# A feed-forward output as three fp16 products, with the hidden activations split by ScalarE and VectorE

## The chip, the cores and the metric

The kernel runs on all 8 cores of one Trainium2 chip. Cores 2b and 2b + 1 both compute image b, and each of the two keeps one half of the output's channels. The metric is the device time in microseconds of the slowest core. Each core has five engines that run their own instruction queues in order and hand work to each other by semaphores: TensorE (PE; PEld is its weight load), VectorE (DVE), ScalarE (ACT), GpSimd (POOL) and SyncE (SP), which issues most DMAs.

## The reference

A batch of 4 images of 128 channels and 64x64 pixels goes through a windowed attention with a residual, and then, as 4096 tokens of 128 features, through a token layer and a spectral layer. Cut to what matters here:

```python
def _L1_attn_ref(x, theta, phi_ffn, w1, b1, w2, b2, gamma1, beta1, gamma2, beta2):
    attn = _quantum_attn(x, theta)                 # products of cosines, per 8 features
    x1 = _layernorm(x + attn, gamma1, beta1)
    q = jnp.cos(phi_ffn) * jnp.cos(x1[..., :8])    # 8 numbers per token
    h = jax.nn.relu(jnp.einsum('bsq,fq->bsf', q, w1) + b1)    # 2048 hidden values
    ffn = jnp.einsum('bsf,ef->bse', h, w2) + b2               # back to 128
    return _layernorm(x1 + ffn, gamma2, beta2)

x = x + windowed_attention(group_norm(x), Wq, Wk, Wv, rel_h, rel_w)   # 7x7, 8 heads
t = tokens(x)
t = t + _L1_attn_ref(_ln_t(t), ...)
t = t + spectral_layer(_ln_t(t), ...)              # Fourier filters and channel mixing
```

The change concerns `ffn = einsum(h, w2)`, and with it how `h` and `w2` are stored.

## The kernel before

`prepare` loads and reorders the small tensors: the projections of the attention, the masks, and the weights of the feed-forward layer. It turns `w2` into `w2T` (fp32, 16 tiles of 128x128) through PSUM and ScalarE, splits `w1` and `b1` into three bf16 parts and stacks them as `w1s`.

`strips` is a software pipeline over 8 strips of 8 pixel rows (512 tokens). Step i does four things at once: the attention of strip i (`att`), the first half of the token layer of strip i-1 (`mid`), the feed-forward of strip i-2 (`ffn`), and the last norms and the output of strip i-3 (`fin`). So steps 2 to 7 hold feed-forward work, and three drain steps (8, 9, 10; `pe_drain`, `act_drain`, `dve_drain`) finish strips 5, 6 and 7. In steps 0 and 1 the class `Filters` also prepares the spectral layer in slots.

A step begins with the keys of the strip (`pe_keys`, L458) and the projections (`pe_project`, L473 to L504). Then come ten units u = 0 to 9. The order of the instructions in a unit is written out by hand, for each engine on its own. TensorE's order in a unit is:

```python
pe_scores(u)            # 16 matmuls, banks psS0 to psS3
pe_turn(u - 1, 0)       # 4 transposes of the probabilities, bank psT
pe_hidden(2u)           # one matmul of 512 columns, bank psH
pe_output(...)          # OUT_LATE (strip i-3) and the first of OUT_EARLY
pe_turn(u - 1, 1)
pe_hidden(2u + 1)
pe_output(...)          # the second of OUT_EARLY
pe_values(u - 2)        # 32 small matmuls, bank psO
```

`pe_output(f)` multiplies one hidden tile of 128x512 by a 128x128 tile of `w2T` in four matmuls, into bank psF (L604); it is called for 16 values of f per strip. `OUT_EARLY = {4: (0,), 5: (1, 2), 6: (3, 4), 7: (5,), 8: (6, 7)}` and `OUT_LATE = {0: (13,), 1: (14,), 2: (15,)}` say in which unit each stands, and f = 8 to 12 stand in `pe_project` of the next step. There is one bank for the hidden values, psH: `pe_hidden` waits until `act_relu` (L747) has read the tile before it.

ScalarE's order in a unit is: copy of the first transposes (`act_pt`, L713), relu of tile 2u, copy of the second transposes, four exponentials of unit u (`act_exp`, L705), relu of tile 2u + 1. VectorE's order is: `dve_max(u)` (L834, four instructions that read the scores out of PSUM and take their maxima), and behind it in unit 0 `dve_mid3`, in 1 `dve_mid4`, in 3 `dve_out` and `dve_fin1` (L909, reads psF) and `dve_mid4c`, in 4 `dve_keep_x1b`, `dve_mid5` and `dve_keep_x1`, in 5 `dve_out` and `dve_fin2`, in 6 `dve_fin2b`, in 7 `dve_out` and `dve_fin3`, in 8 the rest. `dve_out` in units 3, 5, 7 and 9 waits for `pe_values` of the same unit, which is the last thing TensorE does there. GpSimd copies windows and residuals and takes the roots of the norms.

After the strips come `spectrum`, `channel_mix` (whose matmuls, L1679, are fp16 with 128 moving columns) and `inverse`.

## Time and profile before

| | |
|---|---|
| median of 3 runs | 1003.59 us (994.87 to 1007.81) |
| the profiled execution, its own time | 1006.76 us |
| its span, slowest core (core 7) | 1005.0 us |
| spans of the 8 cores | 987.6 to 1005.0 us |
| mean granted TensorE clock of the cores | 0.866 to 0.881 |
| busy on core 7 | PE 83%, DVE 64%, ACT 56%, POOL 37% |

The profile is of one execution on the slowest core. A busy share is an average over stages with different limits. A duration of a matmul is that of one instruction with its fill; how fast a series goes is read from the starts. One fp32 matmul of the program is two instructions in the trace, so one call of `pe_output` is 8 instructions. [...]

### The profile page before, as it was taken

What the parts mean: (1) busy time and instruction counts of PE and PEld (TensorE: products, weight loads), DVE (VectorE), ACT (ScalarE), POOL (GpSimd) and SP (SyncE); (2) the same over time, 40 slices, a digit from 0 to 9 for tenths busy, and PEclk for the clock granted to TensorE, in tenths of its full rate; (3) what the DMA queues carried; (4) which work ended last, traced back from release to release, by engine and by line L of the source; (5) the groups of instructions that cost most, each with busy time, mean ns of one, the idle gap of its engine ahead of it and who ended that gap; (6) DMA issues with size and microseconds to landing.
All of it is one profiled execution on the core that took longest, in us unless ns stands there. A gap on an engine that the chain in (4) does not pass through costs nothing. (4 is left out here: it accounts for less than half of the span.)

```text
span 1005.0 us, 25533 instructions; the slowest of 8 cores (987.6 to 1005.0 us)
## 1 busy us (share of the span) xinstructions
PE 831.6 (83%) x10080; PEld 675.7 (67%) x10080; DVE 642.1 (64%) x2204; ACT 565.1 (56%) x1283; POOL 373.8 (37%) x455
## 2 busy tenths in 40 slices
PE   1688978899889899898898986935989898989854
PEld 1466855656768668567686664735888888888854
DVE  4357493342555456564564475552999999999982
ACT  2254456466484784764837635303777877777740
POOL 3110030020104004022040031320799999999980
PEclk9965755759999899898997677977999999999996
DMA  6251140000000001001000000006200000000002
GB/s 150 85 133 44 43 65 6 2 11 2 1 2 23 7 3 27 2 2 27 3 17 1 2 17 0 17 22 158 80 12 9 11 9 10 10 9 10 8 13 48
DMA packets 45048, 27.62 MB, mean 27 GB/s; under 512 B 31344, under 2 KB 40704, under 8 KB 44416
## 3 DMA queue, kind: packets, MB, share of 16 engines
q1 hardware_dynamic: 41936, 25.18, 11.1%
q8 instruction: 80, 1.31, 0.6%
q10 hardware_dynamic: 2992, 0.80, 0.4%
q14 instruction: 40, 0.33, 0.1%
HBM read 19.10 MB, written 4.78 MB: 24 GB/s over the span
## 5 line engine op out<-in xcount | busy, mean ns | idle before, releaser
L1830 DVE SCALAR_TENSOR_TENSOR cm_A<-cm_ring,s_V,cm_A 128x256 f32<-128x256 f32 x336 | 160.3, 477 | 0.7
L834 DVE CUSTOM_DVE_ANT_0 st_Sm<-st_psS,k_mask 128x196 f32<-128x196 f32 x256 | 77.1, 357 | 130.0 <-PE st_psS L520 119.5
L604 PE MATMUL st_psF<-k_w2T,st_h 128*128 128x128 f32 x1024 | 154.9, 303 | 0.5 <-DVE st_late L909 0.5
L1830 DVE SCALAR_TENSOR_TENSOR cm_B<-cm_ring,s_V,cm_B 128x256 f32<-128x256 f32 x320 | 152.5, 477 | 0.0
L604 PEld LDWEIGHTS st_psF<-k_w2T,st_h 128*128 128x128 f32 x1024 | 135.1, 208 | 20.2 <-issue 18.3
L713 ACT COPY st_PT<-st_psT 98x512 f32<-98x512 f32 x128 | 74.9, 585 | 112.2 <-PE st_psT L537 112.1
L537 PE MATMUL st_psT<-k_ident,st_Pr 128*98 128x128 f32 x512 | 104.1, 339 | 28.7 <-ACT st_PT L713 25.4
L1886 POOL TENSOR_TENSOR cm_PA<-cm_PA,cm_ZA 128x512 f32<-128x512 f32 x80 | 102.0, 1275 | 47.9 <-ACT cm_ZB L1767 47.9
L1679 PE MATMUL cm_ring<-s_mhl,cm_X1hi 128*128 128x128 f16 (+1 forms) x1152 | 102.6, 218 | 14.7 <-DVE cm_B L1830 13.6
L1679 PE MATMUL cm_ring<-s_mhl,cm_X0hi 128*128 128x128 f16 (+1 forms) x1152 | 101.9, 218 | 12.0 <-DVE cm_B L1830 11.1
L537 PEld LDWEIGHTS st_psT<-k_ident,st_Pr 128*98 128x98 f32 x512 | 67.1, 155 | 64.3 <-issue 51.4
L1767 ACT ACTIVATE cm_ZA<-cm_ring,s_V 128x256 f32<-128x256 f32 x160 | 76.5, 478 | 47.5 <-PE cm_ring L1679 47.5
L1886 POOL TENSOR_TENSOR cm_PB<-cm_PB,cm_ZB 128x512 f32<-128x512 f32 x80 | 102.4, 1280 | 0.0
L1679 PEld LDWEIGHTS cm_ring<-s_mhl,cm_X1hi 128*128 128x128 f16 x1152 | 85.8, 98 | 23.5 <-DVE cm_B L1830 22.2
L1679 PEld LDWEIGHTS cm_ring<-s_mhl,cm_X0hi 128*128 128x128 f16 x1152 | 86.4, 98 | 19.5 <-DVE cm_B L1830 18.3
L1679 PE MATMUL cm_ring<-s_mhl,cm_X1lo 128*128 128x128 f16 (+1 forms) x576 | 97.8, 218 | 0.0
L705 ACT ACTIVATE st_Pr<-st_Sm,st_nmax 128x196 f32<-128x196 f32 x256 | 96.7, 451 | 1.7 <-DVE st_nmax L834 1.6
L1679 PE MATMUL cm_ring<-s_mhl,cm_X0lo 128*128 128x128 f16 (+1 forms) x576 | 97.5, 218 | 0.0
L552 PEld LDWEIGHTS st_psO<-st_V,st_PT 98*64 98x64 f32 x2048 | 81.3, 162 | 18.5 <-issue 16.3
L747 ACT ACTIVATE st_h<-st_psH 128x512 f32<-128x512 f32 x128 | 75.8, 592 | 31.2 <-PE st_psH L591 31.1
L552 PE MATMUL st_psO<-st_V,st_PT 98*64 98x17 f32 x2048 | 87.7, 230 | 0.0
L1042 POOL TENSOR_SCALAR st_vf<-st_mvf 128x4 f32<-128x4 f32 x16 | 3.8, 237 | 210.4 <-DVE st_mvf L802 210.4
(318 smaller groups left out, 1515.3 us busy)
## 6 DMA issues: line engine op xcount, KB each, us to landing
pr_x<-in_x_dram SPq DMA_DIRECT2D x4, 512.0 KB, 8.3
st_strip<-in_x_dram SPq DMA_DIRECT2D x8, 256.0 KB, 3.1
s_f<-table_f SPq DMA_DIRECT2D x1, 2048.0 KB, 11.6
st_h<-in_L_ffn_M_phi_plus_dram SPq DMA_DIRECT2D x16, 128.0 KB, 3.4
st_h<-n_L_ffn_M_phi_minus_dram SPq DMA_DIRECT2D x16, 128.0 KB, 3.6
u_dram<-st_uhl SPq DMA_DIRECT2D x64, 32.0 KB
fw_u<-u_dram SPq DMA_DIRECT2D x8, 256.0 KB, 5.0
s_f2g<-table_f SPq DMA_DIRECT2D x1, 2048.0 KB, 13.4
```

The source lines that it names most:

```text
L537: mm = pe.transpose(psT[0:HALF, (2 * n + hf) * P:(2 * n + hf + 1) * P], Pr[u % 2][:, 2 * part + n, HALF * hf:HALF * hf + HALF], pers["iden ...
L552: mm = pe.matmul(psO[64 * q:64 * q + 64, (HC + 1) * g:(HC + 1) * (g + 1)], PT[s][:, 2 * j + hf, 64 * q:64 * q + 64], V[:, 2 * (2 * r + q) ...
L604: mm = pe.matmul(psF[:, r * P:(r + 1) * P], h[:, f, r * P:(r + 1) * P], tok["w2T"][:, f, :], start=(f == 0 and r == 0), stop=(f == FT - 1) ...
L705: ins = act.activation(Pr[s][:, j, :], Sm[s][:, j, :], ACT.Exp, scale=-1.0, bias=nmax[s][:, j:j + 1])
L713: act.copy(PT[u % 2][:, 4 * part:4 * part + 4, :].rearrange("p w c -> p (w c)"), psT[0:HALF, :])\
L747: act.activation(h[:, 2 * u + n, :], psH[:], ACT.Relu).then_inc(S[("relu_even", "relu_odd")[n]], 1)
L834: ins = v.tensor_tensor_reduce(Sm[s][:, j, :], psS[j][:, 0:KEYS], pers["mask"][:], -1.0, 3.0e38, ALU.add, ALU.min, nmax[s][:, j:j + 1])
L1042: ch.link(pool.tensor_scalar(vv[:, 0], mv[:, :, 1], 1e-5, None, ALU.add))
L1679: mm = pe.matmul(out[:, 2 * q + v, 0:EH * n], X[blk % 2][hx][:, q ^ r, v].rearrange("d j b -> d (j b)"), mhl[:, hm, r, k:k + n, :].rearran ...
L1767: ins = act.activation(t[:, i, :].rearrange("p (s e) -> p s e", s=4), term(ring[g % NRING][:], i), ACT.Copy, scale=V[:, v, r, blk, k + i:k ...
L1830: v.scalar_tensor_tensor(out=sums(s), in0=term(z, i), scalar=value, in1=so_far, op0=ALU.mult, op1=ALU.add).then_inc(d_summed, 1)
L1886: pool.tensor_tensor(s[:], s[:], z[:], ALU.add).then_inc(p_summed, 1)
```

## The change

- `h` becomes two fp16 tiles per hidden tile, a high and a low half (`h[:, 0, f]`, `h[:, 1, f]`), and `w2T` two fp16 tiles (high, low). `w1` and `b1` are first scaled per hidden unit by a bound, so that `h` fits in fp16, and `w2` is scaled by the same bound and by its own maximum; `h_gain` undoes both when psF is read.
- `pe_output` does three fp16 products instead of one fp32 product: high x high, high x low, low x high; 12 matmuls instead of 4.
- In steps 2 to 7 ScalarE writes relu(psH) as fp16 (the high half), and then VectorE reads the same bank and writes max(psH, 0) - high as fp16 (`dve_low`). The next `pe_hidden` waits for `h_lo` instead of the relu.
- VectorE's lows stand behind `dve_max` by `LOW_AT`: 0 in unit 0, then 2u - 1 and 2u in unit u, 15 in unit 8.
- In the drain steps the hidden tiles go round the four psS banks (`split=True`); ScalarE writes the high half and an fp32 copy, and GpSimd subtracts (`pool_low`) and writes the low half. GpSimd's drain is ordered by hand in `pool_drain`.
- The preparation of the feed-forward weights leaves `prepare` and goes, as `FeedForwardWeights`, into step 0 of the strips: the loads of `w1` and `b1` at its start, the turn of `w2` through psF and psH behind the projections, a chain on VectorE ahead of its first `dve_max` (`dve_first`), the turn of the `w1` stack in units 1 to 4, and the split of `w2` in unit 4.
- `h_hi`, `h_lo`, some shared buffers, and an extra wait of `Filters` on the split of `w2` go with it.

```diff
+        LOW_AT = [[f for f in (2 * u - 1, 2 * u) if 0 <= f < FT] for u in range(10)]
...
-        def pe_hidden(pe, k, u, n):
-            if n:
-                pe.wait_ge(S["relu_even"], 8 * k + u + 1)
-            elif u:
-                pe.wait_ge(S["relu_odd"], 8 * k + u)
+        def pe_hidden(pe, k, u, n, split=False):
+            if split:
+                f = 2 * u + n
+                pe.wait_ge(S["qt_copied"], k + 1)
+                if k == NSTRIP - 2 and f < 4:
+                    pe.wait_ge(S["scores_read"], 16 * NSTRIP)
+                else:
+                    at = FT * (k - NSTRIP + 2) + f - 4
+                    pe.wait_ge(S[("relu_even", "relu_odd")[f % 2]], at // 2 + 1)
+                pe.matmul(psS[f % 4][:], tok["w1s"][:, P * f:P * f + P], tok["qT"][:], start=True, stop=True)\
+                    .then_inc(S["h_ready"], 1)
+                return
+            f = 2 * u + n
+            if f:
+                pe.wait_ge(S["h_lo"], FT * k + f)
...
-            pe.wait_ge(S[("relu_even", "relu_odd")[f % 2]], 8 * k + f // 2 + 1)
+            pe.wait_ge(S["h_lo"], FT * k + f + 1)
             for r in range(NPAIR):
-                mm = pe.matmul(psF[:, r * P:(r + 1) * P], h[:, f, r * P:(r + 1) * P], tok["w2T"][:, f, :], ...)
+                for m, (hh, hw) in enumerate(((0, 0), (0, 1), (1, 0))):
+                    mm = pe.matmul(psF[:, r * P:(r + 1) * P], h[:, hh, f, r * P:(r + 1) * P], tok["w2T"][:, hw, f, :], ...)
...
+            bank = psS[f % 4] if split else psH
+            act.activation(h[:, 0, f, :], bank[:], ACT.Relu).then_inc(S["h_hi"], 1)
+            if split:
+                act.wait_ge(S["h_lo"], FT * k + f + 1 - NFULL)
+                act.activation(h_full[(FT * k + f) % NFULL], bank[:], ACT.Relu).then_inc(S[("relu_even", "relu_odd")[n]], 1)
...
+        def dve_low(v, k, f):
+            v.wait_ge(S["h_hi"], FT * k + f + 1)
+            v.scalar_tensor_tensor(out=h[:, 1, f, :], in0=psH[:], scalar=0.0, in1=h[:, 0, f, :],
+                                   op0=ALU.max, op1=ALU.subtract).then_inc(S["h_lo"], 1)
...
             for u in range(10):
                 if att and u < 8:
                     dve_max(v, i, u)
+                if ffn:
+                    for f in LOW_AT[u]:
+                        dve_low(v, i - 2, f)
...
+        def pool_low(pool, k, f):
+            pool.wait_ge(S["h_hi"], FT * k + f + 1)
+            pool.wait_ge(S[("relu_even", "relu_odd")[f % 2]], 8 * (k - NSTRIP + 2) + f // 2 + 1)
+            pool.tensor_tensor(h[:, 1, f, :], h_full[(FT * k + f) % NFULL], h[:, 0, f, :], ALU.subtract).then_inc(S["h_lo"], 1)
...
+    def dve_first(self, v):
+        v.wait_ge(S["w1_in"], 32)
...
+        for n in range(4):
+            v.wait_ge(S["w2_turned"], n + 1)
+            v.tensor_tensor(self.w2h[:, 4 * n:4 * n + 4, :], self.banks[n % 2][:]..., self.bound[...]..., ALU.mult)\
+                .then_inc(S["w2_kept"], 1)
+        v.wait_ge(S["w2_kept"], 4)
+        v.tensor_reduce(self.mx[:, 0:1], self.w2h.rearrange("f k e -> f (k e)"), AX.X, ALU.max, apply_absolute_value=True)
...
+        if u == 4:
...
+            v.tensor_scalar(self.tok["w2T"][:, 0], self.w2h, mx[:, 2:3], None, ALU.mult).then_inc(S["split"], 1)
+            v.wait_ge(S["split"], 1)
+            v.scalar_tensor_tensor(out=self.tok["w2T"][:, 1], in0=self.w2h, scalar=mx[:, 2:3], in1=self.tok["w2T"][:, 0],
+                                   op0=ALU.mult, op1=ALU.subtract).then_inc(S["split"], 1)
```

## Rows read from the trace of the kernel before

**Rows 1.** The page, busy time of each engine: us (share of span) xinstructions

```profile
PE 831.6 (83%) x10080; PEld 675.7 (67%) x10080; DVE 642.1 (64%) x2204; ACT 565.1 (56%) x1283; POOL 373.8 (37%) x455
```

**Rows 2.** Windows: stretch, length, busy us (x) of PE PEld DVE ACT POOL, PEclk, DMA

```profile
121.00:176.00 55.00, 44.05 (x565) 30.26 (x564) 32.77 (x134) 31.79 (x67) 7.67 (x12) 0.56 0.20 33
...
195.00:246.00 51.00, 44.92 (x502) 30.55 (x501) 21.21 (x115) 35.56 (x76) 6.39 (x13) 0.77 0.02 7
...
399.00:446.00 47.00, 40.94 (x524) 29.92 (x523) 25.90 (x129) 34.62 (x74) 2.58 (x5) 0.93 0.01 2
...
532.00:588.00 56.00, 50.35 (x555) 36.31 (x553) 26.74 (x133) 34.78 (x74) 3.48 (x6) 0.76 0.01 1
```

**Rows 3.** Timeline of PE, step 6, first scores and next keys: start us, us

```profile
466.37 0.60 PE L520 MATMUL st_psS<-st_K,st_Q 32*64 32x196 f32 x16 [0.33 <-ACT st_V L689]
...
512.07 1.09 PE L458 MATMUL st_psS<-k_xpad,k_wk 128*128 128x490 f32 x2
```

**Rows 4.** Timeline of PE, a unit without an output and the next one's start

```profile
416.23 0.59 PE L520 MATMUL st_psS<-st_K,st_Q 32*64 32x196 f32 x16
...
417.33 0.39 PE L591 MATMUL st_psH<-k_qT,k_w1s 54*128 54x512 bf16 x1
...
419.03 1.13 PE L552 MATMUL st_psO<-st_V,st_PT 98*64 98x17 f32 x32
420.09 0.59 PE L520 MATMUL st_psS<-st_K,st_Q 32*64 32x196 f32 x16
```

**Rows 5.** Timeline of DVE from unit 2 into unit 4 of the same step

```profile
417.04 0.36 DVE L834 CUSTOM_DVE_ANT_0 st_Sm<-st_psS,k_mask 128x196 f32<-128x196 f32 x1 [5.87 <-PE st_psS L520]
...
418.17 0.08 DVE L834 DVE_READ_ACCUMULATOR2_ANT st_nmax<- 128x1 f32 x1
...
420.98 0.69 DVE L909 TENSOR_TENSOR st_late<-st_psF,st_late 128x512 f32<-128x512 f32 x1
...
422.86 0.36 DVE L834 CUSTOM_DVE_ANT_0 st_Sm<-st_psS,k_mask 128x196 f32<-128x196 f32 x1
```

**Rows 6.** Timelines of ACT and PE, hand-overs of psH in the drain

```profile
645.76 0.39 PE L591 MATMUL st_psH<-k_qT,k_w1s 54*128 54x512 bf16 x1
...
646.19 0.60 ACT L747 ACTIVATE st_h<-st_psH 128x512 f32<-128x512 f32 x1 [2.24 <-PE st_psH L591]
...
646.84 0.39 PE L591 MATMUL st_psH<-k_qT,k_w1s 54*128 54x512 bf16 x1 [0.69 <-ACT st_h L747]
```

**Rows 7.** Timeline of PE, the last outputs, and fp16 matmuls of the channel mixing

```profile
650.53 10.98 PE L604 MATMUL st_psF<-k_w2T,st_h 128*128 128x128 f32 x96
...
762.09 0.28 PE L1679 MATMUL cm_ring<-s_mhl,cm_X1hi 128*128 128x128 f16 x2
...
762.26 0.28 PE L1679 MATMUL cm_ring<-s_mhl,cm_X1hi 128*128 128x128 f16 x2
```

**Rows 8.** Timeline of PE, a unit at the low clock (step 7)

```profile
549.65 0.96 PE L520 MATMUL st_psS<-st_K,st_Q 32*64 32x196 f32 x16
550.54 1.09 PE L537 MATMUL st_psT<-k_ident,st_Pr 128*98 128x128 f32 x4
551.56 0.60 PE L591 MATMUL st_psH<-k_qT,k_w1s 54*128 54x512 bf16 x1
...
553.93 1.91 PE L552 MATMUL st_psO<-st_V,st_PT 98*64 98x17 f32 x32
555.77 0.96 PE L520 MATMUL st_psS<-st_K,st_Q 32*64 32x196 f32 x16
```

**Rows 9.** Timelines of DVE and POOL, a norm alone and with GpSimd at work

```profile
626.16 1.12 DVE L809 TENSOR_SCALAR st_late<-st_late,st_mvf,st_vf 128x128 f32<-128x128 f32 x4 [1.47 <-POOL st_vf L1043]
...
632.25 2.38 DVE L809 TENSOR_SCALAR st_late<-st_late,st_mvf,st_vf 128x128 f32<-128x128 f32 x4 [1.47 <-POOL st_vf L1043]
...
632.19 1.04 POOL L1048 TENSOR_TENSOR st_late<-st_late,k_half 128x512 f32<-128x512 f32 x1
```

**Rows 10.** Source L1459: a long DVE operation, ns min/median/max

```profile
L1459 DVE SCALAR_TENSOR_TENSOR s_mhl<-st_h,fi_scale,s_mhl x1: 2617/2617/2617, 160.4 to 160.4; 128x2304 f16<-128x2304 f32 x1
```

More of the change, by code:

```diff
@@ L111, in prepare @@
         psG = ctx.enter_context(nc.psum_tensor("pr_psG", [P, 512], F32))
-        psW = [ctx.enter_context(nc.psum_tensor(f"tw_ps{n}", [P, 4, P], F32)) for n in range(6)]
         XLOADS, STATS = 4, 8
@@ L378, in strips @@
         t0, t0m, t0g = (sb("st_" + n, [P, NPAIR, P]) for n in ("t0", "t0m", "t0g"))
-        n0, arg, turns, c, x1 = (sb("st_" + n, [P, NPAIR, P]) for n in ("n0", "arg", "turns", "c", "x1"))
+        early = sb("st_early", [P, 5, STOK])
+        n0, arg, turns, c, x1 = (early[:, n].rearrange("p (r c) -> p r c", r=NPAIR) for n in range(5))
         late = sb("st_late", [P, 5, STOK])
@@ L465, in pe_project @@
             if ffn:
-                wait(pe, "relu_odd", 8 * (i - 2))
+                wait(pe, "h_lo", FT * (i - 2))
             if i in (1, 2):
@@ new lines, in pool_keep_mid, with pool_mid_root, pool_fin_root, pool_step @@
+        def pool_keep_mid(pool, k):
+            wait(pool, "sin_in", 2 * k)
+            pool.wait_ge(S["t0_ready"], 4 * (k + 1))
+            pool_copy(pool, t0m[:], t0[:]).then_inc(S["t0_kept"], 1)
+        def pool_mid_root(pool, ch, k, n):
+            pool_root(pool, ch, "mid", mvm, vm, 2 * k + n + 1)
+        def pool_fin_root(pool, ch, k, n):
+            pool_root(pool, ch, "fin", mvf, vf, 2 * k + n + 1)
+        def pool_step(pool, roots, i, mid=True, ffn=True, fin=True, more=True):
+            pool_windows(pool, i)
@@ L1067, in pool_step @@
             if mid:
-                wait(pool, "sin_in", 2 * (i - 1))
-                pool.wait_ge(S["t0_ready"], 4 * i)
-                pool_copy(pool, t0m[:], t0[:]).then_inc(S["t0_kept"], 1)
-                pool_root(pool, roots, "mid", mvm, vm, 2 * i - 1)
-                pool_root(pool, roots, "mid", mvm, vm, 2 * i)
+                pool_keep_mid(pool, i - 1)
+                pool_mid_root(pool, roots, i - 1, 0)
+            for u in range(10):
+                if mid and u == 1:
+                    pool_mid_root(pool, roots, i - 1, 1)
+                if fin and u == 5:
+                    pool_fin_root(pool, roots, i - 3, 0)
+                if fin and u == 8:
+                    pool_fin_root(pool, roots, i - 3, 1)
@@ L1073, in pool_step, with pool_lows, pool_drain @@
             if fin:
-                pool_root(pool, roots, "fin", mvf, vf, 2 * (i - 3) + 1)
-                pool_root(pool, roots, "fin", mvf, vf, 2 * (i - 3) + 2)
                 pool_choose(pool, i - 3)
+        def pool_lows(pool, k, fs):
+            for f in fs:
+                pool_low(pool, k, f)
+        def pool_drain(pool, roots):
+            a, b, c = NSTRIP - 3, NSTRIP - 2, NSTRIP - 1
+            pool_keep_fin(pool, a)
+            pool_keep_ffn(pool, b)
+            pool_keep_mid(pool, c)
+            pool_mid_root(pool, roots, c, 0)
+            pool_lows(pool, b, range(0, 9))
+            pool_mid_root(pool, roots, c, 1)
+            pool_lows(pool, b, range(9, FT))
+            pool_fin_root(pool, roots, a, 0)
+            pool_lows(pool, c, range(0, 4))
+            pool_choose(pool, a)
+            pool_lows(pool, c, range(4, 6))
+            pool_fin_root(pool, roots, a, 1)
+            pool_lows(pool, c, range(6, 10))
+            pool_keep_fin(pool, b)
+            pool_keep_ffn(pool, c)
+            pool_fin_root(pool, roots, b, 0)
+            pool_lows(pool, c, range(10, 14))
+            pool_choose(pool, b)
+            pool_lows(pool, c, range(14, FT))
+            pool_fin_root(pool, roots, b, 1)
+            pool_keep_fin(pool, c)
+            pool_fin_root(pool, roots, c, 0)
+            pool_choose(pool, c)
+            pool_fin_root(pool, roots, c, 1)
@@ L1095, in _ @@
             sp_load(sp, 0)
+            weights.load(sp, w1, b1)
             filters.load(sp, *spectral)
@@ L1134, in _ @@
             pool.wait_ge(S["one"], 1)
-            run(pool, lambda eng, i, **parts: pool_step(eng, roots, i, **parts), lambda eng, i, **parts: pool_step(eng, roots, i, att=False, more=False, **parts))
+            run(pool, lambda eng, i, **parts: pool_step(eng, roots, i, **parts), lambda eng, i, **parts: None)
+            pool_drain(pool, roots)
 KF = 16
```

211 lines of the change are left out of this document (140 added, 71 removed).

## The prediction

> **What bounds the kernel now.** I read the page's busy line first: TensorE is the busiest engine at 83% of the span, VectorE stands at 64% and ScalarE at 56% [rows 1]. A kernel like that invites a change that takes work from TensorE and gives it to VectorE, but a share of the span does not say what a unit of a strip waits for. So I then read windows by stage, and after them the timelines of the engines inside one unit. In a full step TensorE is busy 40.9 of 47 us at a clock of 0.93 [rows 2], and a unit without an output matmul is 3.86 us from one start of the scores to the next (416.23 to 420.09) [rows 4]. TensorE goes through such a unit with hardly a gap; VectorE takes the maxima and is idle for some 2 us behind them [rows 5]. The reader should see that TensorE's in-order queue is the bound, and that nothing in the queue before now waits for the VectorE work of its own unit. The stretch of units is 45.7 us in a full step (466.37 to 512.07); for the first feed-forward step I read it as 50 us and for the last as 55.5 us, each a little less than its window of 51 and 56 us, at a clock of 0.77 and 0.76 [rows 2, 3].
>
> **What the products save.** 96 fp32 instructions take 10.98 us and are 12 calls of the output, so one call is 0.915 us. Three fp16 matmuls of the same 128 columns start 0.17 us after the three before them (762.09 to 762.26), so 12 of them take 0.67 us [rows 7]. That is 0.245 us a call, 31 us over 128 calls at the high clock, if TensorE's own work is the limit where they stand. I count 6 us of it for certain, for the 25 calls in the projections, which are dense and don't wait for VectorE. The calls in the units are in the layout below.
>
> **What the new wait costs.** psH is a single bank. Before, the next hidden matmul starts 0.05 us after the relu of the tile before it [rows 6]. Now it starts after VectorE's low half. The operation isn't in the trace; the nearest row is the addition out of psF at 0.69 us for the same 128x512 [rows 5]. It could be as short as 0.45 us or as long as 0.8 us; I take 0.69, since it too reads one PSUM bank and one SBUF tile.
>
> Now I lay out one unit, with the start of its scores at 0. The maxima start at 0.81 and take 1.13 us until the next operation can start (417.04 to 418.17) [rows 4, 5]. Behind them in VectorE's queue stands the low half of tile 2u - 1, which ends at 2.63. The hidden matmul of tile 2u waits for it and starts at 2.68. TensorE is through with the scores and the first transposes at 1.1 us (416.23 to 417.33) [rows 4], and then it stands still for 1.6 us, with everything of its queue behind it. The hidden matmul hands over to the relu after 0.43 us (645.76 to 646.19), the relu takes 0.60 [rows 6], I allow 0.10 until VectorE starts, the low half takes 0.69, TensorE follows after 0.05: the second hidden matmul starts at 4.54. It holds TensorE for some 0.32, an output behind it takes 0.67, and the values 1.06 (419.03 to 420.09) [rows 4, 7]. The unit is 5.9 us long with no output or one, and 6.6 us with two; today one without an output is 3.86 us.
>
> Three units have more in VectorE's queue ahead of their maxima. In unit 1 `dve_mid3` (nine operations, some 3 us) now starts only behind the low half of tile 0, which waits for a relu that stands behind a table load, a copy and the exponentials of unit 0 in ScalarE's queue: unit 0 becomes 5.5 us and unit 1 6.7. In unit 4 the maxima start 2.77 us after the scores (420.09 to 422.86) [rows 4, 5] because `dve_out` waits for the values of unit 3. That was hidden; now both hidden matmuls are behind it and the unit is 7.9 us. Units 5 and 6 become 7.4 and 7.9 us by the same kind of waits. With 5.9 us for units 2, 3 and 7, and 3.5 us for unit 8, the stretch is 56.6 us, 10.9 us more than before, all at the high clock.
>
> **What the clock makes of it.** [...] Steps 1 and 2 run their units at a mean of 0.56 and 0.77 although TensorE is busy 44.1 of 55 us and 44.9 of 51 us [rows 2]. In step 7 the low clock held through whole units: scores at 549.65 and 555.77, with matmuls back to back between [rows 8]. New units have fewer output columns and idle 1.6 to 2.5 us each, so they look more like those of steps 1 and 2 than like those of the full step. At the low clock I take the scores at 0.89, a set of transposes at 1.02, a hidden matmul at 0.54 (its 0.60 less what the next one covers), the values at 1.84 [rows 8] and an output at 1.34 (twice 0.67). The same layout then gives 7.5 us for a unit without an output, 8.3 with one, 9.65 with two, 9.9 and 10.5 for units 4 and 6, and 74.1 us for the stretch. I take the share of the low clock as two thirds: 0.56 and 0.77 as mean clocks mean 88% and 46% at the low level, and the middle is 67%. That gives 68.3 us for a full step.
>
> [...]
>
> **The sum.** Steps 3 to 6: 4 x (68.3 - 45.7) = 90 us. Step 7: 68.3 - 55.5 = 13 us. Step 2 has no work of a finished strip, so its units come to 70.6 us at the low clock and 54 at the high, 65 in the mixture: 15 us more than 50. Projections: 6 us saved, and about 5 us lost because they now begin at the low clock: -1. Step 0 gets the split of `w2` on VectorE in unit 4: two operations of 2048 elements, each at most 2048/2304 of 2.62 us [rows 10], so 4.6 us together; idle time of VectorE could cover all of it, so 0 to 4.6, taken as 3.5, since the longer of them is of the row's own kind. The start: `prepare` ends some 4 us earlier without the stack, and the new chain (four turns of `w2` in TensorE's queue, each pair waiting for VectorE, and a reduction over 2048 elements ahead of the first maxima) takes about as much: 0, with -4 and +4 as bounds. One DMA of `b1` in 4-byte pieces is in that chain; nothing in the trace has that form, and it is within those bounds only if it lands in a few us.
>
> The drain: the hidden tiles get four banks, but each low half is now a GpSimd operation of 1.04 us [rows 9], 32 in a row with the roots and copies between, and ScalarE makes two passes over each tile. By laying GpSimd's queue out I get the last output about 8 us earlier than before. Against it stands what the rows show when both engines work: four VectorE operations of a norm took 2.38 us with GpSimd's multiplication beside them, where the same four at 626.16 took 1.12 [rows 9]. In the drain GpSimd would be busy almost always beside VectorE's long chain. I take 0 for the drain, with -8 and +10 as ends.
>
> [...]
>
> Together: 90 + 13 + 15 - 1 + 3.5 + 0 = 120.5 us on the profiled execution's 1006.8 us (a span of 1005.0 and 1.8 around it), 1127 us. That execution lies 3 us above the median of the runs (1003.6), so the forecast is 1124 us.
>
> **The rivals.** *The clock stays high.* [...] Then steps 3 to 6 cost 4 x 10.9, step 7 1.1 and step 2 4 us, together 49; less 6 in the projections and 8 in the drain, plus 3.5: 39 us, some 1045. For it: a full step today keeps the high clock for most of its length, with some waits in it. Against it: new units are idle for 30 to 40% of their time.
>
> *All units at the low clock, and the drain at its bad end.* 4 x 28.4 + 18.6 + 20.6 + 1.4 + 4.6 + 10 = 169 us, some 1172.
>
> *The products pay (the other side).* If VectorE's low half and its hand-overs were covered by other TensorE work, the 31 us of products (34 at the clock granted) and 8 us of the drain would come off: about 965 us. This is one mechanism, the place where the hidden matmul stands in TensorE's queue; it decides as soon as a unit stays under what it takes today (3.86 us without an output) [rows 4]. The queue order speaks against it: the second hidden matmul can't start before 4.5 us.
>
> *The change doesn't do what it says.* If the 12 fp16 matmuls went at the pace of their weight loads and not at 56 ns, an output would cost more than 0.915 us. L1679 has a new weight load for each matmul too, and keeps the pace [rows 7], so I give this little; it would add to the main case.
>
> **How the numbers follow.** The main case, a mixture of clocks, 1085 to 1165: 0.62. The high clock, around 1045: 0.20. All low with a bad drain, or slow fp16 matmuls, above 1165: 0.10. The products pay, below 983: 0.04. Half of the wait is covered and the gains nearly balance it, within 2%: 0.04. Under 2% this kernel's runs can't tell a change from none. The predicted time is 1124 us; the range from 1045 to 1170 takes in the rival with the high clock and the bounds of the unknown costs. Chances: faster 0.04, same 0.04, slower 0.92.
>
> **What would show it.** In the units of the profile after: a start of the scores every 5.9 us or more; TensorE idle ahead of the hidden matmul, released by VectorE and no longer by the relu; one `dve_low` of about 0.69 us; windows of the units with a clock of 0.6 to 0.75; output groups 0.67 us long where the clock is high; the drain about as long as now. I would be wrong if the low half were much shorter than 0.69, if TensorE's clock stayed above 0.9 in the units, or if the first step waited long for `w1` and `b1`.

## The result and the profile after

The changed kernel takes 1146.37 us (median of 4 runs, 1144.42 to 1147.71), the kernel before 999.9 us on the same chip (median of 4, 994.87 to 1007.81): a ratio of 1.1455 with a 95% interval from 1.1367 to 1.1543. The forecast was 1124 us.

First the page of the slowest core after: busy time, and the granted clock in 40 slices. It answers to [rows 1].

```profile
PE 887.9 (78%) x10594; PEld 702.3 (61%) x10594; DVE 737.1 (64%) x2317; ACT 583.1 (51%) x1311; POOL 412.2 (36%) x487
...
PEclk9956656558757857656866865778579999999996
```

The products were to relieve TensorE, and its busy time rose by 56 us (831.6 to 887.9). The row of the clock tells why: over the strips (slices 3 to 25) it is mostly at 5 to 8 tenths, and a matmul then takes longer: the 16 instructions of one unit's scores 0.96 us at a clock of 0.50 (487.14, below), where they took 0.59 at 1.00 before [rows 4]. VectorE has 95 us more work and the same share. The windows by stage, which answer to [rows 2], say it for whole stretches (columns as there):

```profile
121.00:176.00 55.00, 44.69 (x568) 30.68 (x567) 34.59 (x138) 32.84 (x69) 7.80 (x12) 0.56 0.20 33
195.00:268.00 73.00, 57.69 (x551) 39.56 (x549) 31.64 (x131) 36.77 (x76) 6.39 (x13) 0.55 0.02 5
...
465.00:539.00 74.00, 58.58 (x570) 40.17 (x569) 37.12 (x149) 35.59 (x75) 3.56 (x6) 0.54 0.01 1
645.00:717.00 72.00, 54.94 (x604) 38.57 (x602) 37.49 (x154) 35.83 (x75) 3.96 (x7) 0.62 0.01 1
```

Step 1, which has no feed-forward work, is as it was. From step 2 on each stretch of units is 15 to 27 us longer; where step 5 had a clock of 0.93 it has 0.54. Windows of the kernel before over the unit of [rows 4] and over that of [rows 8] have the two levels that such values lie between, 1.00 and 0.50:

```profile
416.23:420.09 3.86, 3.41 (x61) 2.23 (x58) 1.22 (x8) 3.08 (x8) 0.00 (x0) 1.00 0.00 0
549.65:555.77 6.12, 5.89 (x60) 3.64 (x58) 1.22 (x8) 3.61 (x9) 0.00 (x0) 0.50 0.02 4
```

Of the 240 quarter microseconds from 532 to 592 there, 118 are at 1.00 and 117 at 0.50. TensorE's timeline of step 5 begins and ends so (answers to [rows 3]; 72.6 us from one row to the other, where it was 45.7 in step 6 before):

```profile
465.72 0.60 PE L499 MATMUL st_psS<-st_K,st_Q 32*64 32x196 f32 x16 [0.33 <-ACT st_V L680]
...
538.35 1.09 PE L434 MATMUL st_psS<-k_xpad,k_wk 128*128 128x490 f32 x2
```

One unit of it, which answers to [rows 4, 8], for TensorE:

```profile
487.14 0.96 PE L499 MATMUL st_psS<-st_K,st_Q 32*64 32x196 f32 x16
488.03 1.09 PE L516 MATMUL st_psT<-k_ident,st_Pr 128*98 128x128 f32 x4
490.19 0.61 PE L579 MATMUL st_psH<-k_qT,k_w1s 54*128 54x512 bf16 x1 [1.07 <-DVE st_h L914]
490.73 1.09 PE L516 MATMUL st_psT<-k_ident,st_Pr 128*98 128x128 f32 x4
492.22 0.60 PE L579 MATMUL st_psH<-k_qT,k_w1s 54*128 54x512 bf16 x1 [0.40 <-DVE st_h L914]
492.75 1.91 PE L531 MATMUL st_psO<-st_V,st_PT 98*64 98x17 f32 x32
494.60 0.96 PE L499 MATMUL st_psS<-st_K,st_Q 32*64 32x196 f32 x16
```

and for VectorE and ScalarE (answers to [rows 5, 6]):

```profile
489.17 0.36 DVE L832 CUSTOM_DVE_ANT_0 st_Sm<-st_psS,k_mask 128x196 f32<-128x196 f32 x1
489.45 0.69 DVE L914 SCALAR_TENSOR_TENSOR st_h<-st_psH,st_h 128x512 f16<-128x512 f32 x1
491.47 0.69 DVE L914 SCALAR_TENSOR_TENSOR st_h<-st_psH,st_h 128x512 f16<-128x512 f32 x1 [1.33 <-ACT st_h L740]
```

```profile
490.84 0.60 ACT L740 ACTIVATE st_h<-st_psH 128x512 f16<-128x512 f32 x1 [1.09 <-PE st_psH L579]
```

Read it as a relay. The scores start at 487.14, the maxima run until 489.45, the low half behind them until 490.14, the hidden matmul starts at 490.19; its relu ends at 491.44, the second low half at 492.16, the second hidden matmul starts at 492.22. The unit is 7.46 us. The groups of the whole run give the sum: the low half ran 96 times for 689 ns, and the hidden matmul stood 96.0 us behind it.

```profile
L914 DVE SCALAR_TENSOR_TENSOR st_h<-st_psH,st_h 128x512 f16<-128x512 f32 x96 | 66.1, 689 | 68.7 <-ACT st_h L740 68.6
...
L579 PE MATMUL st_psH<-k_qT,k_w1s 54*128 54x512 bf16 x96 | 54.0, 562 | 96.0 <-DVE st_h L914 96.0
```

The products do what they say where the clock is high: one call of the output takes 0.68 us of TensorE in the projections (453.01 to 453.69, at 1.00), as [rows 7] had it for another fp16 series.

```profile
453.01 0.84 PE L593 MATMUL st_psF<-k_w2T,st_h 128*128 128x128 f16 x12
453.69 1.04 PE L449 MATMUL st_psH<-k_xpad,k_LB 128*128 128x32 f32 x8
```

L593 has 1536 instructions in the trace, 12 for each of the 128 calls. Before, the same calls of four fp32 matmuls had 1024, which is 8 a call and two for each matmul:

```profile
L604 PE MATMUL st_psF<-k_w2T,st_h 128*128 128x128 f32 x1024 | 154.9, 303 | 0.5 <-DVE st_late L909 0.5
```

The stages of the slowest core, each from one start of the keys to the next (L458 before, L434 after):

| stage | before, us | after, us | difference | forecast |
|---|---|---|---|---|
| start to first keys | 38.6 | 34.5 | -4.1 | 0 |
| step 0 | 63.8 | 69.8 | +6.0 | +3.5 |
| step 1 | 73.7 | 72.2 | -1.5 | 0 |
| step 2 | 70.3 | 91.6 | +21.3 | +15 |
| steps 3 to 6 | 265.7 | 358.7 | +93.0 | +90 |
| step 7, to the end of its values | 75.8 | 90.2 | +14.4 | +13 |
| drain, to the first matmul of the spectrum | 98.3 | 106.6 | +8.3 | 0 |
| the rest | 318.9 | 320.8 | +1.9 | 0 |

Together +139.3 us. The -1 us that was forecast for the projections is inside the steps of this table, and makes the 120.5 us of the forecast.

### The profile page after: what moved, and what is told of

Its sections match the earlier page's. It is cut to its first block and busy times, and to the rows that moved or that the text cites. A ratio compares the mean times of both kernels' runs of the same rounds, so it can differ in the third digit from the quotient of the medians.

```text
span 1144.4 us, 26810 instructions; the slowest of 8 cores (1136.5 to 1144.4 us)
## 1 busy us (share of the span) xinstructions
PE 887.9 (78%) x10594; PEld 702.3 (61%) x10594; DVE 737.1 (64%) x2317; ACT 583.1 (51%) x1311; POOL 412.2 (36%) x487
## 5 line engine op out<-in xcount | busy, mean ns | idle before, releaser
L593 PE MATMUL st_psF<-k_w2T,st_h 128*128 128x128 f16 x1536 | 144.2, 266 | 7.3 <-DVE st_late L907 7.3
L593 PEld LDWEIGHTS st_psF<-k_w2T,st_h 128*128 128x128 f16 x1536 | 124.5, 123 | 35.9 <-issue 26.3
L516 PE MATMUL st_psT<-k_ident,st_Pr 128*98 128x128 f32 x512 | 130.3, 404 | 14.5 <-ACT st_PT L704 13.7
L579 PE MATMUL st_psH<-k_qT,k_w1s 54*128 54x512 bf16 x96 | 54.0, 562 | 96.0 <-DVE st_h L914 96.0
L516 PEld LDWEIGHTS st_psT<-k_ident,st_Pr 128*98 128x98 f32 x512 | 81.5, 186 | 55.8 <-issue 44.1
L531 PEld LDWEIGHTS st_psO<-st_V,st_PT 98*64 98x64 f32 x2048 | 101.8, 197 | 21.8 <-issue 21.6
L914 DVE SCALAR_TENSOR_TENSOR st_h<-st_psH,st_h 128x512 f16<-128x512 f32 x96 | 66.1, 689 | 68.7 <-ACT st_h L740 68.6
L531 PE MATMUL st_psO<-st_V,st_PT 98*64 98x17 f32 x2048 | 108.4, 253 | 0.0
```

What stands on the lines that cost most here:

```text
L516: mm = pe.transpose(psT[0:HALF, (2 * n + hf) * P:(2 * n + hf + 1) * P], Pr[u % 2][:, 2 * part + n, HALF * hf:HALF * hf + HALF], pers["iden ...
L531: mm = pe.matmul(psO[64 * q:64 * q + 64, (HC + 1) * g:(HC + 1) * (g + 1)], PT[s][:, 2 * j + hf, 64 * q:64 * q + 64], V[:, 2 * (2 * r + q) ...
L579: pe.matmul(psH[:], tok["w1s"][:, P * f:P * f + P], tok["qT"][:], start=True, stop=True)\
L593: mm = pe.matmul(psF[:, r * P:(r + 1) * P], h[:, hh, f, r * P:(r + 1) * P], tok["w2T"][:, hw, f, :], start=(f == 0 and r == 0 and m == 0), ...
L914: v.scalar_tensor_tensor(out=h[:, 1, f, :], in0=psH[:], scalar=0.0, in1=h[:, 0, f, :], op0=ALU.max, op1=ALU.subtract).then_inc(S["h_lo"], 1)
```

## The experiments

Each was timed beside the kernel before on the same chip (medians of 1005 to 1008 us there, where it was 999.9 beside the changed kernel; against 1005.2 us the change is a ratio of 1.14). "Stretch" is the time from the first scores of a step to the next keys; the comparisons of it are for the slowest core of each run. An output is one call of `pe_output`, a cast a copy that rounds fp32 to fp16.

**The low half ahead of the maxima.**

```diff
 for u in range(10):
+    if ffn and 1 <= u <= 8: dve_low(v, i - 2, 2 * u - 1)
     if att and u < 8: dve_max(v, i, u)
-    if ffn:
-        for f in LOW_AT[u]: dve_low(v, i - 2, f)
+    if ffn and u < 8: dve_low(v, i - 2, 2 * u)
```

> The changed kernel, with one move in VectorE's queue: the low half of tile 2u-1 stands ahead of the maxima of unit u, and no longer behind them. All work and every wait stay. Hand-over theory (the units are long because the hidden matmul waits for a low half that stands behind the scores and the maxima): hidden matmul 2u no longer waits for the maxima of its own unit, a plain unit at the high clock comes to some 4.4 us, at the low clock to some 6, a full step's stretch of units falls from 72.6 to 50-60 us, the whole to 1040-1090 us, from 1146. VectorE's added work as such (66 us of low halves): nothing changes, 1135-1150. fp16 outputs with fewer columns keep the clock low whatever the waits: the clock of the units stays near 0.53 and the whole is 1090-1130.

Measured: 1091.8 us, ratio 1.0855 (1.0822 to 1.0889). The window of step 5:

```profile
436.80:497.60 60.80, 48.84 (x565) 34.22 (x565) 37.11 (x149) 34.35 (x73) 3.42 (x6) 0.69 0.01 2
```

60.8 us instead of 72.6, with the same operations and the same number of waits. VectorE is as busy as before (37.1), so its work as such is not the cause: 55 us (the difference of the two medians, with what the clock gave back) hung on the place in VectorE's queue of one 0.69 us operation a unit. The time lies just above the 1040 to 1090 that was expected and the stretches (59.3 to 64.0 us in steps 3 to 6) at or above the 50 to 60; the clock is 0.57 to 0.72 in the full steps. A plain unit at the high clock (0.99) is 4.91 us (unit 3 of step 5), not 4.4: the hidden matmuls still wait for VectorE there, 0.54 and 0.84 us.

**The wait without the products.** The kernel before, fp32 products and all:

```diff
+def dve_low(v, k, f):
+    v.wait_ge(S[("relu_even", "relu_odd")[f % 2]], 8 * k + f // 2 + 1)
+    v.scalar_tensor_tensor(out=junk[f % 2], in0=psH[:], scalar=0.0, in1=h[:, f, :],
+                           op0=ALU.max, op1=ALU.subtract).then_inc(S["h_lo"], 1)
 ...
-    pe.wait_ge(S["relu_even"], 8 * k + u + 1)      # pe_hidden; the odd tile likewise
+    pe.wait_ge(S["h_lo"], FT * k + 2 * u + 1)
```

> The kernel before with its fp32 products, and in steps 2 to 7 one VectorE operation for each hidden tile at the places of the change (max of the bank and 0 less h, into fp16 scratch that nothing reads), for which the next hidden matmul waits. The drain, step 0 and the start are those of before. Hand-over theory: the units lengthen as in the change although no product is changed, and the clock falls with them: stretch 70-80 us, clock in it 0.5-0.65, the whole 1110-1180 us. Fewer fp16 columns lower the clock: here no column is gone, so the clock stays near 0.9 and the stretch is that of the layout at the high clock, some 57 us: the whole 1040-1060. fp16 outputs as such are what costs: 1000 us, no change.

Measured: 1128.42 us, ratio 1.123 (1.1191 to 1.1268). Step 4's window and the two groups:

```profile
377.50:445.70 68.20, 51.77 (x521) 36.71 (x521) 35.45 (x139) 34.66 (x73) 2.53 (x4) 0.70 0.01 1
```

```profile
L601 PE MATMUL st_psH<-k_qT,k_w1s 54*128 54x512 bf16 x128 | 65.3, 510 | 109.6 <-DVE fi_phl L919 99.5 <-ACT st_h L757 8.8 <-ACT k_qT L729 1.4
...
L919 DVE SCALAR_TENSOR_TENSOR fi_phl<-st_psH,st_h 128x512 f16<-128x512 f32 x96 | 66.1, 689 | 67.3 <-ACT st_h L757 67.2
```

No product is changed, and most of the loss is there: 12.3 per cent, where the change has 14.0 over the same 1005.2 us. The hidden matmul stands 99.5 us behind the new operation (96.0 in the change), and the clock of the units falls from 0.93 to 0.70 to 0.77. The clock is a little better than in the change (0.53 to 0.63), where the outputs are shorter too; the stretch is 65.4 to 68.5 us instead of 69.0 to 72.6 (steps 3 to 6). The time is inside the expected 1110 to 1180; the stretch (70 to 80) and the clock (0.5 to 0.65) are both better than I wrote.

**The products without the wait.** The low half of `h` is left out in steps 2 to 7:

```diff
-    pe.wait_ge(S["h_lo"], FT * k + f)              # pe_hidden
+    pe.wait_ge(S["h_hi"], FT * k + f)
 ...
-    for m, (hh, hw) in enumerate(((0, 0), (0, 1), (1, 0))):
+    for m, (hh, hw) in enumerate(((0, 0), (0, 1), (int(k >= NSTRIP - 2), 0))):
 ...
-    for f in LOW_AT[u]: dve_low(v, i - 2, f)
```

> The changed kernel with no low half in steps 2 to 7: the hidden matmul waits for the relu alone, as before, and the output takes the high half a second time as its third product (the low half of h is left out in these steps, the count of matmuls is the same). Drain, start and split as changed. Hand-over theory: units of before, less 0.245 us an output; the clock high: stretch 42-46 us, the whole 970-1000 us (31 us of products off, 6 of step 0, 2 of the rest and 8 of the drain on, seen in the stages). Fewer columns lower the clock: stretch 55-65 us at a clock under 0.7, the whole 1040-1100. fp16 outputs as such: above 1050 too, with output groups longer than 0.7 us at the high clock.

Measured: 1016.96 us, ratio 1.0139 (1.0083 to 1.0195). I had expected 970 to 1000 by the hand-over theory: this was its miss. Steps 5 and 6 of the slowest core:

```profile
407.00:455.90 48.90, 42.87 (x565) 30.25 (x565) 27.26 (x138) 34.24 (x73) 3.97 (x7) 0.79 0.01 2
475.20:518.70 43.50, 37.00 (x564) 25.57 (x564) 25.56 (x124) 34.14 (x73) 2.53 (x4) 0.92 0.01 2
```

The two steps hold the same work. At a clock of 0.92 the stretch is 43.5 us, 2.2 less than the 45.7 before: that is what faster products are worth. But four of the five full steps run at 0.79 to 0.82 and take 47.7 to 48.9 (on six of the other cores all five do). So part of the rival holds: without any wait for VectorE's low half, the clock is lower in most steps than before, and the gain is gone. Over steps 2 to 7 the units are 2.5 us longer than before in sum (step 7 is 6.6 us shorter, step 2 4.0 us longer), and the drain adds 7.5 us.

**VectorE's work without the hand-over.** As the last, with `dve_low` back in its places but reading an SBUF tile (`in0=h_full[0]`, times 0; the low half is 0), and only the output waiting for it.

```diff
-    v.scalar_tensor_tensor(out=h[:, 1, f, :], in0=psH[:], scalar=0.0, in1=h[:, 0, f, :], op0=ALU.max, op1=ALU.subtract)
+    v.scalar_tensor_tensor(out=h[:, 1, f, :], in0=h_full[0], scalar=0.0, in1=h[:, 0, f, :], op0=ALU.mult, op1=ALU.mult)
```

> As the run with the products alone, and VectorE again does one operation for each tile at the places of the change, with the same shape of output, but out of SBUF (fp32 scratch times 0 times the high half, so the low half is left out: it is 0); the output waits for it, the hidden matmul does not. Hand-over theory: VectorE has room for 0.7 us twice a unit, so within 15 us of the run with the products alone, 975-1015 us. VectorE's added work as such: most of the loss comes back, 1080-1150. The operation out of SBUF may be shorter or longer than 0.69 us; its row will show it.

Measured: 1029.04 us, ratio 1.0222 (1.0178 to 1.0265), 12 us more than with the products alone.

```profile
L914 DVE SCALAR_TENSOR_TENSOR st_h<-fi_phis,st_h 128x512 f16<-128x512 f32 x96 | 64.7, 697 | 21.9 <-ACT st_h L740 21.7
```

65 us of work on VectorE (697 ns each), with the output waiting for it, cost 12 us. The 117 us between this run and the change are the hand-over and the clock behind it. The time is above the 975 to 1015 that I wrote, because the run that it builds on was; the 15 us over that run that I allowed held.

**Idle time filled.** The changed kernel, and ahead of the hidden matmuls TensorE multiplies a zero tile into psF (or writes unused columns of psO, in units 1 and 3):

```diff
+def pe_filler(pe, u, n, fin):
+    ...
+    for _ in range((10, 8)[n]):
+        pe.matmul(bank[:, 256:512], weights_, w2T_256_columns, start=start, stop=start)
```

> The changed kernel with idle TensorE time filled: in most units of steps 2 to 7, ahead of the first hidden matmul 10 and ahead of the second 8 fp16 matmuls of 256 columns (some 0.11 us each at the high clock), which add zero to psF while its group is open, or write unused columns of psO in units 1 and 3; no wait is taken away or added. Hand-over theory with the clock: the units were laid out as 5.9 us at the high clock and 7.5 us at the low, and the fillers lie in the waits, so the clock of the stretch rises from 0.53 to above 0.8 and the stretch falls from 72.6 to 58-66 us: the whole 1070-1110 us. If the clock does not hang on TensorE's idle time, or the low level is due to something else in the units, the fillers are work on top: the stretch 72-80 us, the whole 1146-1190.

Measured: ratio 1.0958 (1.0929 to 1.0988), some 1104 us (1102.15 and 1104.87), with a span of 1102.5 us in the profiled execution.

```profile
447.30:509.80 62.50, 51.76 (x691) 38.05 (x691) 34.92 (x136) 35.00 (x73) 2.53 (x4) 0.92 0.01 2
```

More work for the bound engine, and the kernel is 4% faster. The clock of the stretch of step 5 goes from 0.53 to 0.92, and 10 us of 72.6 go with it; over steps 3 to 7 it is 7.8 us a step in the mean. This splits the 26 us of step 5 roughly: 10 to the clock, and about 16 to the waits. The fillers hold some of these: units 1 and 4 are 8.2 and 10.7 us here and 7.5 and 9.9 in the change, in spite of the clock (0.86 and 0.68 here, 0.50 there). So the clock's share of step 5 is rather more than 10 us. Unit 3, without an output, is 5.87 us at a clock of 1.00, where the layout at the high clock had 5.9.

**Products alone, and only the two longest idle times filled.** The idle times are those at ScalarE's table loads (1.28 us each), ahead of hidden tile 1 in unit 0 (2.71 us) and ahead of the second transposes in unit 6 (2.09 us).

```diff
+    if ffn and u == 6: pe_filler(pe, 12)
     if att and 1 <= u <= 8: pe_turn(pe, i, u - 1, 1)
+    if fin and u == 0: pe_filler(pe, 12)
     if ffn and u < 8: pe_hidden(pe, i - 2, u, 1)
```

> The run with the products alone (low half of h left out in steps 2 to 7) and 12 filler matmuls of 256 columns (together some 1.3 us at the high clock, adding zero to psF) in each of the two longest idle times of TensorE: ahead of hidden tile 1 in unit 0 (idle 2.71 us) and ahead of the second transposes in unit 6 (idle 2.09 us), where ScalarE loads its tables. If the clock fell in the run with the products alone because of those idle times: the clock is 0.92 in all full steps, each stretch 43.5-44.5 us as its step 6 was, not 47.7-48.9, and the whole 990-1000 us. If it fell because the fp16 outputs have fewer columns all over the unit: no change, 1010-1025. If the fillers are only more work: 1017-1030.

Measured: 984.22 us, ratio 0.9776 (0.9758 to 0.9793), 33 us less than without the fillers.

```profile
387.30:428.60 41.30, 36.90 (x589) 26.48 (x589) 25.64 (x125) 34.09 (x73) 2.53 (x4) 1.00 0.01 2
```

The clock is 1.00 and the stretch 41.2 us in steps 3 to 5 (0.96 in steps 6 and 7), better than the 43.5 to 44.5 us, and the 990 to 1000 for the whole, that I had expected. So filling two idle times a step was enough to bring back the clock of the run with the products alone; all the other units kept their shorter outputs. Fillers also add columns, and no run has them at other places, so that it must be these two places is not shown. The second of them was 1.40 us before the change and 2.09 with the shorter outputs.

**The same fillers in the kernel before.**

```diff
+    if ffn and u == 6: pe_filler(pe, 12)           # 256 columns of w1s, zero tile, bf16
     if att and 1 <= u <= 8: pe_turn(pe, i, u - 1, 1)
+    if fin and u == 0: pe_filler(pe, 12)
```

> The kernel before, unchanged but for 12 filler matmuls of 256 columns (bf16, adding zero to psF while its group is open) in the two longest idle times of TensorE in the units of steps 2 to 7: ahead of hidden tile 1 in unit 0 (idle 2.41 us; steps 3 to 7) and ahead of the second transposes in unit 6 (idle 1.39 us). If the clock follows the idle time here too: the clock in the units 1.00 instead of 0.93 (steps 3 to 6), 0.75 (step 7) and 0.76 (step 2), some 2 us less in each full step and 6 to 9 in step 7: the whole 980-995 us against 1005. If fillers only help where fp16 outputs are: no change, 1000-1012.

Measured: 1007.57 us, ratio 0.9975 (0.9938 to 1.0011): no difference in the metric. Two neighbouring steps of its slowest core:

```profile
264.40:307.40 43.00, 40.18 (x544) 29.45 (x544) 25.73 (x128) 33.86 (x73) 2.53 (x4) 1.00 0.01 2
328.00:382.30 54.30, 51.81 (x544) 37.38 (x544) 25.73 (x128) 34.08 (x73) 2.53 (x4) 0.75 0.01 2
```

The same instructions take 43.0 us at 1.00 and 54.3 at 0.75. The other cores of this run had spans of 984 to 993 us and more steps like the first; the slowest core is the one with a bad step, and the metric counts that one. The fillers did make bad steps rarer: in the profile of the kernel before, five of eight cores have one full step of 52 to 55 us, here one core has two (51.4 and 54.4) and another one of 49.8, and over all executions compared 8 of 72 core spans are above 1000 us, without the fillers 32 of 88. What lets the clock fall in the second step I could not settle; TensorE is busy 51.8 of 54.3 us there and the low level (0.50) holds for 24 us all the same. My expectation (980 to 995) held for most cores, not for the metric.

**Three engines.** ScalarE's relu writes fp32 into a ring of three tiles and frees psH as before; VectorE casts the high half out of the ring, GpSimd subtracts the low half, and only the output waits. All products are there.

```diff
-    act.activation(h[:, 0, f, :], psH[:], ACT.Relu).then_inc(S["h_hi"], 1)
+    act.activation(h_full[(FT * k + f) % NFULL], psH[:], ACT.Relu).then_inc(relu, 1)
 ...
+def dve_high(v, k, f):
+    v.tensor_copy(h[:, 0, f, :], h_full[(FT * k + f) % NFULL]).then_inc(S["h_hi"], 1)
 ...
+    pool_lows(pool, i - 2, LOW_AT[u])              # pool_step
```

> The three fp16 products with the low half off the hand-over: in steps 2 to 7 ScalarE's relu writes fp32 into a ring of three tiles and frees psH as before, VectorE casts the high half from the ring behind the maxima (fp32 to fp16 out of SBUF, some 0.45 us), GpSimd subtracts the low half (some 1.04 us), and only the output waits for it. Drain, start and split as changed. Hand-over theory: near the run with the work but without the wait, 1010-1045 us, with the clock at 0.75-0.85 in the units. VectorE and GpSimd in each other's way: both operations lengthen and the stretch is 55-65 us, the whole 1060-1110. Better than the kernel before: only if the clock holds above 0.9, 965-990.

Measured: 1051.31 us, ratio 1.0436 (1.0417 to 1.0455), stretches of 47.4 to 57.3 us at clocks of 0.89 down to 0.67 (steps 3 to 6). Above the 1010 to 1045 of the first theory. With the 12 fillers at the two places:

```diff
+    if ffn and u == 6: pe_filler(pe, 12)
+    if fin and u == 0: pe_filler(pe, 12)
```

> The run with three engines, with the same 12 filler matmuls in each of the two longest idle times of TensorE. If the clock follows the idle time: 15 to 30 us less than the run with three engines, 985-1020 us, and perhaps below the kernel before. If not: the same as the run with three engines, or up to 10 us more.

Measured: 1042.15 us, ratio 1.0345 (1.0306 to 1.0383). Only 9 us less, where 15 to 30 were expected: here other waits were left. One was VectorE's: the cast of tile 0 waits in unit 0 for a relu, `dve_mid3` stands behind it, the maxima of unit 1 behind that, and the scores of unit 2 waited 2.15 us. So the casts were placed as `dve_high(2u - 2)`, `dve_max(u)`, `dve_high(2u - 1)`:

```diff
+    if ffn and 1 <= u <= 8: dve_high(v, i - 2, 2 * u - 2)
     if att and u < 8: dve_max(v, i, u)
-    if ffn:
-        for f in HIGH_AT[u]: dve_high(v, i - 2, f)
+    if ffn and 1 <= u <= 8: dve_high(v, i - 2, 2 * u - 1)
```

> The run with three engines and fillers, with VectorE's casts moved in its queue: the cast of tile 2u-2 stands ahead of the maxima of unit u and that of tile 2u-1 behind them, so that neither waits for a relu of its own unit, and the nine operations in unit 0 no longer stand behind a cast that waits for a relu. If what was left of the loss in that run is VectorE's queue (its maxima of unit 1 late, scores of unit 2 waiting 2.1 us for them, the clock falling behind that): the stretch 42-46 us, from 52.5, the clock above 0.9, the whole 985-1005 us. If it is VectorE and GpSimd beside each other: 1020-1040, little changed.

Measured: 1027.77 us, ratio 1.0205 (1.0145 to 1.0266). 14 us less, 23 more than hoped: the stretches were 45.7 to 52.0 in steps 3 to 6. GpSimd, ScalarE and TensorE in unit 1 and 2 of step 5:

```profile
416.33 0.31 POOL L1077 TENSOR_SCALAR st_vm<-st_mvm 128x4 f32<-128x4 f32 x1 [13.36 <-DVE st_mvm L816]
416.72 1.04 POOL L1078 TENSOR_TENSOR st_vm<-st_vm,st_power 128x4 f32<-128x4 f32 x1
...
417.73 5.98 POOL L1072 TENSOR_TENSOR st_h<-fi_phis,st_h 128x512 f16<-128x512 f32 x5
418.98 0.60 ACT L759 ACTIVATE fi_phis<-st_psH 128x512 f32<-128x512 f32 x1 [1.57 <-POOL st_h L1072]
...
419.63 0.39 PE L584 MATMUL st_psH<-k_qT,k_w1s 54*128 54x512 bf16 x1 [2.22 <-ACT fi_phis L759]
```

The low halves stood behind a root that waits for VectorE's statistics; the ring filled up, a relu waited 1.57 us, TensorE 2.22, and from 421.5 on the clock was low (0.50) for 20.5 us. Last run: the root behind the lows of unit 1, and 20 fillers in unit 0.

```diff
-    if mid and u == 1: pool_mid_root(pool, roots, i - 1, 1)
     if ffn: pool_lows(pool, i - 2, LOW_AT[u])
+    if mid and u == 1: pool_mid_root(pool, roots, i - 1, 1)
 ...
-    if fin and u == 0: pe_filler(pe, 12)
+    if fin and u == 0: pe_filler(pe, 20)
```

> The run with three engines, fillers and placed casts, with two edits more: in unit 1 GpSimd's low halves stand ahead of its root for the norm, not behind it (there a relu waited 1.57 us for a ring tile, TensorE 2.22 us for that relu, and the clock fell for 20.5 us from 421.5 on), and 20 fillers instead of 12 in unit 0. If that one wait is what costs the clock: the clock 0.93-1.00 in the full steps, the stretch 42-46 us instead of 49.8-52.9, as step 6 of that run was (45.7 at 0.96), and the whole 990-1008 us. If the clock falls elsewhere: 1015-1030.

Measured: 999.66 us, ratio 0.9937 (0.9916 to 0.9958). The windows of steps 5 and 7:

```profile
389.96:433.60 43.64, 37.94 (x596) 27.21 (x596) 34.65 (x138) 34.44 (x73) 19.68 (x19) 1.00 0.01 2
516.00:565.00 49.00, 43.73 (x600) 31.88 (x601) 36.37 (x145) 34.58 (x73) 21.44 (x20) 0.86 0.01 2
```

28 us for one edit of the order and 8 more fillers, made together; which of the two brought it no run separates. It is the one version with the whole computation that beats both kernels, the one before by 0.6%, which is under the 2% that the prediction gave as the least difference its runs can tell. The low half costs 15 us here against the run with products and fillers alone.

**No low half in the drain.** As the products alone, with `pool_low` gone in the drain too (the low half of `h` is left out everywhere).

```diff
 def pool_lows(pool, k, fs):
-    for f in fs: pool_low(pool, k, f)
+    return
```

> The run with the products alone, and no low half in the drain either: GpSimd does none, the output waits for the high half and takes it twice (the low half of h is left out everywhere); ScalarE's two passes over each tile and the four banks stay. The drain, from the last values to the first matmul of the spectrum, was 107.9 us in the run with the products alone and 100.4 in the kernel before. If GpSimd's 32 low halves (their own time and VectorE slowed beside them) are what lengthened it: 88-98 us, as the layout without contention has it. If ScalarE's second pass, or VectorE's own chain, sets it: 103-108. The units as in the run with the products alone.

Measured: 992.54 us, ratio 0.984 (0.9798 to 0.9883); the drain, from the start of the last values on, 84.3 us instead of 107.9 (88 to 98 were expected). The drain's window and groups with the low halves:

```profile
584.40:692.30 107.90, 56.15 (x601) 41.33 (x600) 73.35 (x171) 44.13 (x79) 62.96 (x64) 0.71 0.09 20
```

```profile
L810 DVE TENSOR_SCALAR st_late<-st_late,st_mvf,st_vf 128x128 f32<-128x128 f32 x28 | 16.8, 661 | 17.1 <-POOL st_vf L1061 17.1
...
L864 DVE TENSOR_TENSOR st_early<-st_early,k_theta 128x512 f32<-128x512 f32 x1 | 1.5, 1545 | 0.0
```

and without them:

```profile
585.40:669.70 84.30, 49.96 (x601) 37.11 (x600) 49.18 (x171) 43.40 (x79) 24.64 (x32) 0.78 0.13 32
```

```profile
L809 DVE TENSOR_SCALAR st_late<-st_late,st_mvf,st_vf 128x128 f32<-128x128 f32 x28 | 8.2, 357 | 10.3 <-POOL st_vf L1060 10.3
...
L863 DVE TENSOR_TENSOR st_early<-st_early,k_theta 128x512 f32<-128x512 f32 x1 | 0.7, 692 | 0.0
```

VectorE executes 171 instructions both times, 49.2 us without GpSimd's 32 operations beside them and 73.4 with them. These 24.2 us are as much as the difference of the drain (23.6): VectorE is idle 34.5 us in one and 35.1 in the other. Within its idle time the waits for GpSimd's roots are 17.1 us with the low halves and 10.3 without. ScalarE's second pass is in both, but without the low halves neither it nor the output waits for GpSimd, so the run takes away these waits together with the 24.2 us.

## Why the prediction came out as it did

The sign, the mechanism and the range held; the sum was 19 us short (120.5 forecast, 139.3 measured between the two profiled executions). The other 3 us between 1124 and 1146.4 come from the step to the median: the forecast took 3 us off the profiled execution for it, and after the change the median and that execution are 0.3 us apart.

- **The unit.** The layout for the low clock gave 7.5 us for a unit without an output, 9.9 and 10.5 for units 4 and 6, and 9.65 with two outputs. In step 5 they are 7.46 (487.14 to 494.60), 9.86, 10.50 and 9.65 (unit 5). With one output it gave 8.3, and unit 2 is 8.21. An output, taken as 1.34 us there, is 1.26 us to the start of the transposes behind it (482.51 to 483.77) and 1.39 to that of the values (521.37 to 522.76), both at a clock of 0.50. The low half is 0.69 us as taken. This step of the argument is confirmed, and the run with the wait alone shows that it carries the result.
- **The share of the low clock** was taken as two thirds, 68.3 us a stretch. Steps 3 to 6 had clocks of 0.53 to 0.63, a mean of 0.59, which is 82% at the low level of 0.50, and 70.4 us a stretch. All of the units together (steps 3 to 6) are 7.7 us over the term of 90. The rows of step 1, not the middle between steps 1 and 2, would have been the nearer ones. Of the clock of 0.6 to 0.75 that was named as a sign, steps 4, 6 and 7 have the lower end (0.61 to 0.63), steps 2, 3 and 5 less.
- **Step 2** was taken as the same mixture, +15; it ran at 0.54, nearly all low, for 69.8 us of units, close to the 70.6 that the layout gives for that case. +21.3.
- **The projections.** The 6 us saved are there (19.4 us from keys to first scores instead of 20.5 in steps 4 to 7, 19.0 instead of 20.2 in step 3), the 5 us lost to the low clock are not: the clock of the projections of step 5 is 1.00. So 5 us of the miss in the units was made up here.
- **Step 0 and the start.** +6.0 and -4.1 where +3.5 and 0 stood; with step 1 the sum is +0.4 against +3.5. Step 0 lies outside its bounds (0 to 4.6), the start just at its own (-4 to 4), and the place was wrong: the 3.5 us were for the split of `w2` in unit 4, but unit 4 is 0.4 us longer and those behind it not at all. The projections of step 0 are 1.8 us longer and units 0 to 3 together 3.8; in unit 0 the second scores wait 3.26 us for VectorE's maxima, which stand behind the chain on `w2`.
- **The drain.** 0 was taken between -8 and +10; it was +8.3. This is the step whose middle was wrongly chosen. Four banks and shorter outputs together gained 16 us (84.3 us without the low halves, 100.4 before, from the start of the last values on), and GpSimd's low halves, with VectorE slowed beside them, ate it and more. The row for it was read [rows 9]; I took 0 all the same, although GpSimd was to be busy beside VectorE's chain almost always. The run without the low halves shows the price: VectorE's multiplication by `k_theta` took 692 ns there and 1545 with them.
- **The rest** of the program was +1.9, not forecast; no run looks into it.
- **The rivals.** The clock did not stay high, and the fillers show what it is worth: 8 us a step in the mean and 10 in step 5, with what the fillers themselves hold up still in it. That the products pay was rightly given little here, but not only for the queue order that I named: with the queue order out of the way, the clock (0.79 to 0.82 in four of the five full steps) took their gain as well.

## What to carry to other kernels

When an operation is added to the hand-over of a single PSUM bank, walk the bank's relay through every in-order queue that it passes: where it stands in the queue cost 55 us here, its 65 us of work on the other engine without the hand-over 12. Time taken from TensorE was not gained here where the granted clock was lower after it: the products alone left most full steps at 0.79 to 0.82, and with their two longest idle times filled steps 3 to 5 ran at 1.00. So read the clock by windows for each stage before and after, look for the longest idle times, and try to move or fill those. Price a helper operation on GpSimd beside a busy VectorE by what VectorE loses, not by its own row alone: the same 171 VectorE instructions of the drain took 73.4 us with GpSimd's 32 low halves and 49.2 without.
